# Scattering expert tiles by adding into the output, instead of into parts that are summed at the end

**Profile.** How to read it: one execution, slowest core, us unless ns; L and a number is a source line. 1 busy time by engine, 2 the same in 40 slices (tenths; PEclk the granted TensorE clock), 3 DMA queues, 4 the chain that set the end, 5 groups by cost and what they waited for, 6 DMA issues and landing times.

```text
span 528.2 us, 16425 instructions
## 1 busy us (share of the span) xinstructions
PE 417.6 (79%) x4591; PEld 328.9 (62%) x4592; DVE 352.6 (67%) x1232; ACT 373.2 (71%) x737; POOL 366.2 (69%) x429
## 2 busy tenths in 40 slices
PE   4987998888888887785499999999999999993000
PEld 1543655656665555554388888888888887883000
DVE  2499898777777777776176667777676766672422
ACT  2459777677777777562298999999999998993000
POOL 3157888888888888777167767677777776786565
PEclk9989999888888889788699999999999999998555
DMA  7435142222222241114445555555555555551898
GB/s 204 139 121 150 60 120 80 78 80 82 80 80 80 80 151 40 40 43 150 136 139 184 207 183 184 194 196 194 194 191 193 192 190 176 203 193 41 286 373 294
DMA packets 68537, 79.26 MB, mean 150 GB/s; under 512 B 8493, under 2 KB 49841, under 8 KB 68506
## 3 DMA queue, kind: packets, MB, share of 16 engines
q1 hardware_dynamic: 51418, 56.84, 33.0%
q0 software_dynamic: 8640, 17.84, 9.4%
q10 hardware_dynamic: 8448, 4.20, 2.6%
HBM read 31.56 MB, written 24.02 MB: 105 GB/s over the span
## 4 chain that ended last, share of the span: by engine, by line
POOL 38%; issue 31%; DMA 9%; DVE 8%; PE 5%; SPq 4%; ACT 2%; POOLq 1%; DVEq 1%; ACTq 0%
POOL routed_rows L506 15%; POOL routed_parts L527 13%; DMA part_t<-routed_parts 4%; POOL rstd L489 3%; DMA rows<-routed_rows 3%; POOL rstd L481 2%; POOL meta L535 2%; PE banks L957 2%; DMA routed_rows<-row,slots 2%; DVE xs L1150 2%; SPq L356 1%; PE banks L972 1%; POOL part_t L542 1%; DVE x L1404 1%; DVE h L1266 1%
## 5 line engine op out<-in xcount | busy, mean ns | idle before, releaser
L527 POOL DMA_INDIRECT routed_parts<-y,meta x142 | 139.6, 983 | 68.0 <-issue 53.2
L506 POOL DMA_INDIRECT routed_rows<-row,slots x128 | 137.6, 1075 | 38.2 <-issue 34.4
L1382 DVE SCALAR_TENSOR_TENSOR h<-h 128x512 f16<-128x512 f32 x142 | 99.2, 699 | 48.9 <-ACT h L720 43.8
L957 PE MATMUL banks<-xT,w 128*128 128x256 f16 x852 | 118.0, 276 | 2.4 <-ACT h L717 1.2
L972 PE MATMUL banks<-w_t,h 128*128 128x128 f16 x1704 | 107.1, 219 | 1.4 <-DVE h L1382 1.3
L972 PEld LDWEIGHTS banks<-w_t,h 128*128 128x128 f16 x1704 | 100.9, 98 | 3.6 <-DVE h L1382 1.5
L717 ACT ACTIVATE h<-banks 128x512 f32<-128x512 f32 x142 | 83.0, 585 | 23.2 <-PE banks L957 20.8
L720 ACT ACTIVATE h<-h 128x512 f16<-128x512 f32 x142 | 89.5, 630 | 5.0
L957 PEld LDWEIGHTS banks<-xT,w 128*128 x852 | 74.5, 98 | 17.3 <-issue 5.5
L803 PE MATMUL banks<-w,h 128*128 128x128 f16 x768 | 61.5, 246 | 0.0
L803 PEld LDWEIGHTS banks<-w,h 128*128 128x128 f16 x768 | 54.8, 112 | 8.5 <-DVE h L1266 2.7
(11 more groups left out here) (121 smaller groups left out, 557.3 us busy)
## 6 DMA issues: line engine op xcount, KB each, us to landing
w_t<-w SPq DMA_DIRECT2D x71, 320.0 KB
rows<-routed_rows SPq DMA_DIRECT2D x71, 130.0 KB
part_t<-routed_parts SPq DMA_DIRECT2D x32, 256.0 KB, 4.8
x_t<-in_x SPq DMA_DIRECT2D x16, 256.0 KB, 3.3
adj_t<-in_adj SPq DMA_DIRECT2D x16, 256.0 KB
out<-x ACTq DMA_DIRECT2D x16, 256.0 KB, 5.6
routed_parts<-y,meta POOLq DMA_INDIRECT x142
w_in<-in_L_ffn_W1p SPq DMA_DIRECT2D x8, 256.0 KB
```

The lines of the kernel that those rows point to most:

```text
L506: pool.indirect_dma_start(routed, bass.IndirectOffsetOnAxis(ap=slots[:, g.slot, r, j:j + 1], axis=0), row[:, g.slot, j, r, :], None).then_ ...
L527: pool.indirect_dma_start(parts, bass.IndirectOffsetOnAxis(ap=meta32[:, t2.slot4, a, 1:2], axis=0), y[:, t2.slot, a, :], None).then_inc(s_ ...
L957: mm = pe.matmul(banks[:, 4 + u, v * TILE:(v + 1) * TILE], w16_at(at, 0, a, 2 * u + v), xT[:, t0.slot, b, 0:TILE], start=m == 0, stop=m == 2)
L1382: dve.scalar_tensor_tensor(out=h16[:, t0.slot, 1, u, :], in0=h[:, u, :], scalar=HS, in1=h16[:, t0.slot, 0, u, :], op0=ALU.mult, op1=ALU.su ...
```

**Starting point.**

| what | value |
|---|---|
| time, median of 3 runs | 527.71 us (527.1 to 531.13) |
| span of the profiled execution | 528.2 us |
| busy: PE, DVE, ACT, POOL | 417.6, 352.6, 373.2, 366.2 us |
| PE busy in the 49.20 us from 349.10 to 398.30 us (tile stage) | 48.31 us, granted clock 1.00 |
| DMA share there | 0.55 |
| DMA share from 60 to 225 us (routing stage) | 0.26 |
| SyncE's recorded waits from 290 to 480 us | 3.1 us in 4 waits |

**Task.**

```python
x = x + (adj @ (layernorm(x) @ W) + bias)                  # per graph
n = layernorm(x)
shared = gelu(n @ W1s + b1s) @ W2s + b2s                   # every token
rw = softmax(n @ Wr)                                       # 8 experts
topw, topi = top_k(rw, 2); topw = topw / sum(topw)
routed = sum over the 2 experts of topw * (gelu(n @ W1p[e] + b1p[e]) @ W2p[e] + b2p[e])
out = x + shared + routed
```

**Modification.** The output tensor gets the padding's rows behind the tokens, and the host returns the first 8192. SyncE stores x plus the shared part of each group (256 KB) into the output while the routing stage runs, three of the groups after the first loads of the tile stage, and zeros for the padding's rows. The tiles' scatters then add into the output (`compute_op=ALU.add`). The destination in a row is now the token's number, the same for both ranks. A token comes only once within an expert, so scatters of one expert may overlap; at the first tile of each expert the scatter has to wait until the scatter of the tile before has landed. SyncE makes that wait: for each tile it reads a number from the table `tile_gate`, waits for it, and increments `scatter_allowed`, which GpSimd awaits. `routed_parts`, its loads, GpSimd's and VectorE's adds and the stores at the end are gone.

```diff
-    parts = nc.dram_tensor("routed_parts", (RANKS * TOKENS + PADS * TILE, D), F32, kind="Internal").ap()
+GATE_LAG, STORE_LAG, GATED_FROM = 6, 6, 3
...
+            def store(g):
+
+                wait_apart(sp, (s_y, g.done))
+                sp.dma_start(out[bass.ds(g.number * GT, GT), :].rearrange("(j n) d -> n j d", j=J),
+                             x2[:, bass.ds(g.number * J, J), :]).then_inc(s_out, 16)
...
                     load_x(Group(k, u))
                     load_adj(Group(k, u))
+                    store(Group(k - STORE_LAG // 2, u))
+            for n in range(GROUPS - STORE_LAG, GROUPS - STORE_LAG // 2):
+                store(Group(0, n))
 
 
             sp.wait_ge(s_pad, 1)
+            for n, part in enumerate((slice(0, EXPERTS), slice(EXPERTS, PADS))):
+                sp.dma_start(out[TOKENS + part.start * TILE:TOKENS + part.stop * TILE, :].rearrange(
+                    "(m p) d -> p m d", p=128), pad[:, part, :, 0:D].rearrange("p n a d -> p (n a) d")).then_inc(s_out, 16)
...
-            with sp.Fori(1, TILES // 4) as k:
+            for n in range(GROUPS - STORE_LAG // 2, GROUPS):
+                store(Group(0, n))
+
+            def allow_scatter(t, col):
+
+                at = sp.value_load(tile_gate[0:1, col], min_val=0, max_val=32 * ((TILES + 1) // 2))
+                sp.wait_ge(s_y_out[1 - t.slot], at)
+                sp.sem_inc(s_clear, 1)
+
+            sp.wait_ge(s_gates, 1)
+            for n in range(4, 12):
+                if n - GATE_LAG >= GATED_FROM:
+                    allow_scatter(Tile(0, n - GATE_LAG), slice(n - GATE_LAG, n - GATE_LAG + 1))
+                load_rows(Tile(0, n), slice(n, n + 1))
+                load_w2(Tile(0, n), slice(n, n + 1))
+            with sp.Fori(3, TILES // 4) as k:
                 for v in range(4):
-                    t = Tile(k, v)
+                    t, gated = Tile(k, v), Tile(k - 2, v + 8 - GATE_LAG)
+                    allow_scatter(gated, bass.ds(gated.number, 1))
                     load_rows(t, bass.ds(t.number, 1))
                     load_w2(t, bass.ds(t.number, 1))
             for n in range(TILES // 4 * 4, TILES):
+                allow_scatter(Tile(0, n - GATE_LAG), slice(n - GATE_LAG, n - GATE_LAG + 1))
                 load_rows(Tile(0, n), slice(n, n + 1))
                 load_w2(Tile(0, n), slice(n, n + 1))
-
+            for n in range(TILES - GATE_LAG, TILES):
+                allow_scatter(Tile(0, n), slice(n, n + 1))
...
             for n in range(2):
                 sp.wait_ge(s_y_out[n], 32 * ((TILES + 1 - n) // 2))
-            part_v = parts[0:RANKS * TOKENS, :].rearrange("(r p b) d -> p r b d", r=RANKS, p=128)
-
-            def load_parts(b):
-                wait(s_sum, b.number - SLOTS + 1)
-                for r in range(RANKS):
-                    sp.dma_start(part_t[:, b.slot, r, :, :],
-                                 part_v[:, r, b.graphs, :]).then_inc(s_part_in[b.slot], 16)
-
-            blocks(sp, load_parts)
-            sp.wait_ge(s_out, 16 * BLOCKS)
+            sp.wait_ge(s_out, 16 * (GROUPS + 2))
...
-                last = pool.iota(row32[:, n, :, :, D + 1], pattern=[[1, J], [TOKENS, RANKS]], base=J * n,
-                                 channel_multiplier=GRAPHS)
+                last = pool.iota(row32[:, n, :, :, D + 1], pattern=[[NODES, J], [0, RANKS]], base=J * NODES * n,
+                                 channel_multiplier=1)
...
             steps(pool, step, 4)
 
+            pool.wait_ge(s_out, 16 * (GROUPS + 2))
+
             def tile_step(tx, t0, t1, t2):
                 if t2:
                     wait_apart(pool, (t_y, t2.done))
+                    if isinstance(t2.number, int) and t2.number < GATED_FROM:
+                        wait(s_y_out[1 - t2.slot], min(t2.number, 1) * 32)
+                    else:
+                        wait_apart(pool, (s_clear, t2.number - GATED_FROM + 1))
                     for a in range(2):
                         pool.indirect_dma_start(
-                            parts, bass.IndirectOffsetOnAxis(ap=meta32[:, t2.slot4, a, 1:2], axis=0),
-                            y[:, t2.slot, a, :], None).then_inc(s_y_out[t2.slot], 16)
+                            out, bass.IndirectOffsetOnAxis(ap=meta32[:, t2.slot4, a, 1:2], axis=0),
+                            y[:, t2.slot, a, :], None, compute_op=ALU.add).then_inc(s_y_out[t2.slot], 16)
...
-            def add_parts(b):
-
-                wait(s_part_in[b.slot], (b.uses + 1) * 32)
-                pool.tensor_tensor(part_t[:, b.slot, 0, :, :], part_t[:, b.slot, 0, :, :], part_t[:, b.slot, 1, :, :],
-                                   ALU.add).then_inc(s_part_sum, 1)
-
-            blocks(pool, add_parts)
...
-            def store(b):
-                wait(s_sum, b.done)
-                act.dma_start(out_v[:, b.graphs, :], x2[:, b.graphs, :]).then_inc(s_out, 16)
-
-            blocks(act, store)
...
+                link(dve.tensor_tensor(starts[:, :, :], over_e(tiles_end[:, 3, :]), over_t(tile_no[:, :]), ALU.is_equal))
+                link(dve.tensor_reduce(is_start[:, :], starts[:, :, :], AX.X, ALU.max))
+                dve.scalar_tensor_tensor(out=tile_gate[:, :], in0=is_start[:, :], scalar=32.0,
+                                         in1=gate_base[:, 0:TILES], op0=ALU.mult, op1=ALU.add).then_inc(s_gates, 1)
...
-            def add_routed(b):
-                wait(s_part_sum, b.done)
-                dve.tensor_tensor(x2[:, b.graphs, :], x2[:, b.graphs, :], part_t[:, b.slot, 0, :, :],
-                                  ALU.add).then_inc(s_sum, 1)
-
-            blocks(dve, add_routed)
```

More of the change, by code:

```diff
@@ L172, in build @@
         tile_row = sb("tile_row", [1, TILES], I32)
+        starts, is_start = sb("starts", [1, TILES, EXPERTS]), sb("is_start", [1, TILES])
+        gate_base, tile_gate = sb("gate_base", [1, TILES + 1]), sb("tile_gate", [1, TILES], I32)
         tile_w, tile_word = sb("tile_w", [1, TILES], I32), sb("tile_word", [1, TILES], I32)
@@ L179, in build @@
         y = sb("y", [128, 2, 2, D])
-        part_t = sb("part_t", [128, SLOTS, RANKS, BLOCK, D])
         row32 = row[:, :, :, :, :].bitcast(I32)
@@ L212, in build @@
         s_y_out = [sem(f"y_scattered{n}") for n in range(2)]
-        s_part_in = [sem(f"parts_loaded{n}") for n in range(SLOTS)]
-        s_out = sem("out_stored")
+        s_out, s_gates, s_clear = sem("out_stored"), sem("gates_ready"), sem("scatter_allowed")
         s_apart = sem("waits_apart")
@@ L241, in build @@
         t_meta = sem("tile_meta")
-        s_part_sum, s_sum = sem("part_sum"), sem("sum_ready")
         def w16_at(base, layer, part, c):
@@ L260, in build @@
         PARTS = ((0, 0), (0, 1), (1, 0))
[L262 to L268, removed]
         block = ctx.enter_context(nc.Block())
@@ L453, in _ @@
                       allow_small_or_imprecise_dtypes=True)
+            pool.iota(gate_base[:, :], pattern=[[32, (TILES + 1) // 2], [32, 2]], base=-32, channel_multiplier=0,
+                      allow_small_or_imprecise_dtypes=True)
             for n in range(2):
-                last = pool.iota(row32[:, n, :, :, D + 1], pattern=[[1, J], [TOKENS, RANKS]], base=J * n,
-                                 channel_multiplier=GRAPHS)
+                last = pool.iota(row32[:, n, :, :, D + 1], pattern=[[NODES, J], [0, RANKS]], base=J * NODES * n,
+                                 channel_multiplier=1)
             last.then_inc(s_zero, 1)
@@ L471, in make_padding @@
                 pool.wait_ge(s_zero, 2)
-                pool.iota(pad32[:, :, :, D + 1], pattern=[[TILE, PADS], [1, 2]], base=RANKS * TOKENS,
+                pool.iota(pad32[:, :, :, D + 1], pattern=[[TILE, PADS], [1, 2]], base=TOKENS,
                           channel_multiplier=2).then_inc(s_pad, 1)
@@ L496, in destinations @@
                 dest = row32[:, g.slot, :, :, D + 1]
-                pool.tensor_scalar(dest, dest, 2 * J, None, ALU.add).then_inc(s_dest, 1)
+                pool.tensor_scalar(dest, dest, 2 * J * NODES, None, ALU.add).then_inc(s_dest, 1)
             def scatter(g, j):
@@ L736, in _ @@
             tile_steps(act, tile_step)
-            out_v = out.rearrange("b n d -> n b d")
-            def store(b):
-                wait(s_sum, b.done)
-                act.dma_start(out_v[:, b.graphs, :], x2[:, b.graphs, :]).then_inc(s_out, 16)
-            blocks(act, store)
         @block.tensor
@@ L1425 @@
         args.append(nc.dram_tensor(f"in_{name}", a.shape, mb.dt.from_np(a.dtype), kind="ExternalInput").ap())
-    args.append(nc.dram_tensor("out_0", (GRAPHS, NODES, D), mb.dt.from_np(np.dtype("float32")),
+    args.append(nc.dram_tensor("out_0", (TOKENS + PADS * TILE, D), mb.dt.from_np(np.dtype("float32")),
                                kind="ExternalOutput").ap())
@@ L1429 @@
     r = run_bass_kernel_spmd(nc, [arrays], core_ids=[0])
-    return r.results[0]["out_0"]
+    return r.results[0]["out_0"][:TOKENS].reshape(GRAPHS, NODES, D)
```

**Forecast.** The prediction took SyncE's loop as close to the pace, beside a TensorE 98% busy. Its sum was 527.7 - 38 + 25 + 6 = 521 us, put at 519 for possible overlap of register work, range 495 to 544.

**Outcome.** Slower: a run takes 55.5% more time than it did.

The changed kernel takes 824.37 us (median of 4 runs, 824.29 to 826.16), the kernel before 528.37 us beside it: a ratio of 1.555 (interval 1.546 to 1.564). The last stage is gone as intended, and the tile stage has grown from 218 to 546 us.

What follows compares the result with a forecast made beforehand.

Steps and rivals of the forecast that it cites:

- The removed last stage: Closing stage after the last scatter: 40 us go away, 2 us stay for the last landing, a gain of 38 us.
- The stores of the shared part: Routing stage: the stores lie under it, where DMA share is low, and were counted as nothing.
- SyncE's extra work: Tile stage: table read, wait and increment for each of 67 tiles cost 25 us, between 13 and 37 us.
- no slack at all: Case for SyncE's loop in the tile stage: every added instruction lengthens the turn, 37 us in all.
- a turn of 2.70 us that is all SyncE needs: Case for SyncE's tile loop: its shortest turn suffices, so the new turn is 3.26 us, 13 us over 67 tiles.
- The changes of expert: Tile stage: at some eight changes the scatter waits for the one before to land, 6 us for all.
- The adding scatter: Tile stage: an accumulating scatter might hold GpSimd longer than a plain one's 0.95 us; no separate price or chance.
- one way to 543 us: Slower case, tile stage: SyncE without slack, 37 us, plus 16 us at expert changes; slower by over 1% had 0.25.

**Why the prediction was wrong.**

**The main cause: the permission closes a ring between SyncE and GpSimd.** The permission is SyncE's table read, wait and increment, for which GpSimd's scatter waits. SyncE gives the permission for tile t only after the row load of tile t+5, which waits for GpSimd's copy of the row data of tile t+1, which GpSimd makes after scatter t-1; and scatter t waits for the permission. Three and a quarter microseconds of SyncE and 4.6 us of GpSimd, which ran side by side before, follow each other in every tile: 7.8 us instead of 3.1. With the permission for tile t put before the loads of tile t+4 instead of t+6, and nothing else changed, the kernel took 600.91 instead of 824.37 us, and before those of t+5 595.76 us (one run). That is 223 of the 296 us lost. With scatters that write instead of adding, but the ring kept, it still took 746.61 us (one run).

**The step that failed** was the pricing of the permission as SyncE's work (25 us) and as about eight waits at changes of expert (6 us), with no term for the order in which it stands. Against these 31 us the stretch from the first to the last scatter grew by 328 us. I took the instructions and asked how many fit into a turn; I never asked what stood ahead of them in SyncE's order, and what that waited for. Both halves were in the code: the permission stands behind a row load, and the row load waits for a copy that GpSimd makes behind a scatter. A cost per instruction can't find this. The question that finds it is: for which tile is each waited event, and does the chain from one permission lead to the next?

**The removed last stage: right in size, by two errors that cancel.** It was taken as 38 us: 40 us that go, counted from the first load of the parts, less 2 us for the last landing. Counted from the last scatter issued, the kernel before took 42.6 us to its end, and the changed kernel takes 4.8 us (817.95 to 822.7): 38 us less, but both terms were over 2 us too small.

**The stores of the shared part: put at nothing, small.** In the changed kernel GpSimd waits 14.6 us for these stores to land before its first row copy of the tile stage, and the first scatter comes 4.3 us later than before.

**SyncE's extra work: right in kind, too small.** I took 25 us, with 37 us as the upper bound, from about 0.56 us for each of 67 tiles. With the ring opened and writing scatters SyncE's turn grew from 3.07 to 3.86 us, 0.79 us x 71 = 56 us, and the kernel took 556.87 us against 532.07 us before. A bare read and increment put into SyncE's loop of the kernel before cost 42 us (571.54 against 529.91 us). Two errors made the term small: I took 25 us as a middle between no slack and a turn of 2.70 us that is all SyncE needs, though a mean of 3.07 us with hardly a recorded wait left little room for slack; and I summed the durations of the read's instructions, about 0.56 us, though with the gaps between them the permission takes 0.76 us in the changed kernel's chain of waits.

**The changes of expert: 6 us predicted.** In the changed kernel they hardly show: SyncE records one wait for a landing, 12.2 us in the last 33 us of the span, and none before it: there a landing takes 3.3 us, and SyncE's loads between two permissions 3.25 us. With the ring opened and writing scatters SyncE waits 17.1 us in 8 waits for a landing, and its turns there are about 12 us longer in all (an estimate from the spacing of its loads); with adding scatters it waits 49.5 us in 8 waits.

**The adding scatter: named, not sized.** The prediction had a scatter that holds GpSimd longer only as one way to 543 us, without a price of its own. GpSimd's record for one scatter grew from about 0.97 to 1.57 us, and its landing from 2.3 us (in the run that writes and keeps the ring) to 3.3 us. With the ring opened, adding cost 44 us (600.91 against 556.87 us), where 142 x 0.6 us would be 85 us. That about half is hidden, because SyncE's turn of 3.86 us is close to the 3.8 to 4.3 us of GpSimd's own, is my reading and not shown; the 44 us can also hold the later landing, which `y` with its two buffers and the changes of expert wait for. With the ring closed adding cost 78 us (824.37 against 746.61 us).

The Trainium skill bears on two of these steps. Its page "Perfetto Trace Analysis", section "DMA Instruction — SWDGE (GPSIMD)", says that the recorded end of such an instruction is the end of descriptor generation, not of the data's move. The trace agrees: 1.57 us recorded, 3.3 us from issue to landing. Its page "DMA: Bandwidth & Descriptors", section "Rules for kernel authors", says that an accumulating DMA reads its destination and writes it later with nothing holding the bytes in between, and that one should wait for the earlier DMA's semaphore. That is the reason for the permission at all; no run here leaves the wait out, so none shows what would be lost.

**The account, by the traces.** From the kernel before (528.2 us) to the changed one (822.7 us): first scatter 4.3 us later (272.4 against 268.1 us), tail 38 us shorter, scatters spread over 545.6 instead of 217.6 us, 328 us more. Of these 328, about 61 us are there with ring and adding both gone (SyncE's turn, with the expert changes), 43 us come with the adding, and 224 us with the ring. The split depends on the order: taken out first, the adding is worth 78 us, and the ring then 190 us (746.61 against 556.87 us). Even the first part alone lies outside the range of 495 to 544 us: without ring and adding the kernel took 556.87 us.

**What to carry to other kernels.**

A permission that one engine gives to another belongs ahead of anything in the giver's order that waits for the receiver; write down, for each waited event, the tile number, and walk the ring once around before pricing the instructions. An engine that only issues transfers can be at its limit: here SyncE recorded 3.1 us of waits in 190 us, and a table read put into its loop cost nearly its full time. And when a stage is moved under another, ask first whether that other stage has room on the engine that must carry the new order, here SyncE and GpSimd: removing 38 us at the end was paid with 61 us even with the ring opened and scatters that only write.

**What the runs showed of the hardware.**

- A scatter of 128 rows of 512 bytes that adds takes GpSimd 1.57 us, one that writes 0.97 us (medians of 142 in the changed kernel and with only the adding taken out), and its landing comes at 3.3 instead of 2.3 us after the issue. The landing is no fixed price: in the kernel before, with scatters that write and a DMA share of 0.55, the landings that the trace gives have a median of 4.8 us (2.7 to 6.1). The page of the profile counts 24544 packets of GpSimd's queue with adding and 8640 without, for the same 17.84 MB.
- A table read into a register on SyncE costs more than its instructions' records: load 0.27 to 0.36 us, register work 0.15 us and small ones, but 0.65 us (with one increment) in the time of the kernel, and 0.76 us (with wait and increment) from one instruction to the next in the changed kernel.
- What SyncE's stream has of work per tile is hardly seen in busy times, since issuing and register instructions aren't counted as busy; the spacing of its issues and the near absence of waits showed it.
